# A convolution block on eight cores: the output projection as three f32r passes, and the block convolution one step later

## The chip, the cores and the metric

One Trainium2 chip, all 8 cores, one program. Each core takes half of the rows of one image, with one row more at the edge; the lower half is computed upside down, so that all cores run the same program on 128 x 64 x 512 outputs. The metric is the device time of the slowest core in microseconds (us). TensorE (PE in the rows; PEld is its weight load), VectorE (DVE), ScalarE (ACT) and GpSimd (POOL) compute, each in the order of its own program; SyncE (SP) issues every DMA, also in order. They wait for one another on semaphores only.

## The reference

```python
y = rmsnorm(x) * g                       # over the 128 channels, x is (4, 128, 128, 512)
a, b = split(w_in @ y + b_in)            # 2 x 256 channels
y = a * sigmoid(b)
y = silu(depthwise_conv_3x3(y) + b_dw)   # 256 channels, causal along the last axis
return x + w_out @ y + b_out
```

## The kernel before, in words

The work goes by pairs of rows: 1024 tokens, 33 fronts (input side) and 32 pairs (output side). The 256 gated channels are two halves of 128. Half 0 is convolved on TensorE ("the block convolution"): y0 is moved by DMA into yb, in which a partition holds one of 32 channels of a group and one of four places (2 rows x 2 phases), so that a 3x3 tap set becomes four 128x128 matrices for each of the four groups; the Silu of the result (zb) is moved back by DMA to z0. Half 1 is convolved on VectorE as nine taps accumulated in PSUM (p_tap), the first of them by ScalarE.

Input projection and block convolution run as three f32r passes: an fp32 value v is split into hi (a copy rounded to f32r) and lo = v - hi, and w_lo*v_hi + w_hi*v_hi + w_hi*v_lo is accumulated. The copies to hi (`xn_high`, `block_high`, L370, L402) are ScalarE's, the subtractions (`xn_low`, `block_low`, L317, L325) GpSimd's. The output projection (`project_out`, L714 and L716) multiplies plain fp32: two matmuls a row, each of them two records in the trace.

A step s of the loop treats front s of the input side, the taps and the block convolution of pair s - 2 and the output of pair s - 3. The order is written out by hand for each engine; a wait holds up all that stands behind it on the engine. TensorE: `project_b(s, 0)`, convolution of group 0, `project_a(s, 0)`, group 1, output row 0, `project_b(s, 1)`, group 2, `project_a(s, 1)`, group 3, output row 1, `sum_squares(s + 3)` (L655). ScalarE: tanh of half 0 (L382), Silu of group 0 (L414), `half_up` (L390, makes the sigmoid of the tanh), Silu of the taps (L436), Silu of group 1, `xn_high`, `square` (L361), tanh of half 1, Silu of group 2, `half_up`, `block_high`, Silu of group 3, the first tap (L425). VectorE: residual of row 1 (`add_residual`, L593), `mean_squares` (L535), taps 0 to 2 (L580), `gate0` (L547), tap 3, residual of row 0, taps 4 to 6, `gate1` (L562), tap 7. GpSimd: `normalise` (L310), `inverse_rms` (L302), `xn_low`, `block_low`.

PSUM's eight banks: p_b, p_a and p_tap have two each, p_o one, and p_blk's bank is shared: columns 0 to 255 take the block convolution, 256 to 511 (p_norm) the sums of squares. So an output row waits until the residual has read the row ahead of it (`o_ready`), the next group's convolution until Silu has read the last one (`zb_ready`), and the first group's convolution also until `mean_squares` has read p_norm (`ms_read`). Only near the end do the convolution and the odd output rows get the banks that the projections leave.

Of the kernel before, what the change touches and what calls it, by code (L numbers as in the profile page):

```python
# [7 lines left out]
HB = 2  # L8
ROWS = 2
PH = 2  # L10
Q = 32
G = 128 // Q
X_SLOTS, Y1_SLOTS, BLOCK_SLOTS = 9, 4, 3
# [5 lines left out]
def conv_block(nc, x, g_norm, w_in_t, b_in, w_dw, w_blk, b_dw, b_blk, w_out_t, b_out, out):  # L19
# [13 lines left out]
    STEPS = FRONTS + 3  # L33
# [23 lines left out]
    LAST_CONV = G * (PAIRS - 1)  # L57

    def conv_bank(n):
        return (p_blk[:, :], p_a[:, 0, :], p_a[:, 1, :], p_b[:, 0, :])[n - LAST_CONV if n > LAST_CONV else 0][:, 0:TB]  # L60

    TWO_OUT = ROWS * (PAIRS - 2)
# [24 lines left out]
    with ctx:  # L87
# [13 lines left out]
        win = sb("win", [128, 2 * HB * 128])  # L101
        win_hi = sb("win_hi", [128, 2 * HB * 128], f32r)
        win_lo = sb("win_lo", [128, 2 * HB * 128], f32r)
        wout = sb("wout", [128, HB, 128])
        wdw = sb("wdw", [128, KH * KW])
# [11 lines left out]
        xsq = sb("xsq", [128, 2, PT])  # L117
# [3 lines left out]
        rinv_b = sb("rinv_b", [128, 2, PT])  # L121
# [11 lines left out]
        z1 = sb("z1", [128, 2, ROWS, T])  # L133
        s1 = sb("s1", [128, 2, ROWS, PH, TB])
# [32 lines left out]
        first_done, tap_done, z1_ready = sem("first_done"), sem("tap_done"), sem("z1_ready")  # L167
        p_o_ready, o_ready = sem("p_o_ready"), sem("o_ready")
# [6 lines left out]
        def _(sp):  # L175
# [31 lines left out]
            def spread_rinv(m):  # L207
                if not valid(m, FRONTS):
                    return
                sp.wait_ge(rinv_out[m % 2], 16 * (m // 2 + 1))  # L210
                if m >= 2:
                    sp.wait_ge(xn_ready, m - 1)
                begin = first_token(m)
                sp.dma_start(rinv_b[:, m % 2, begin:],
                             rinv_dram[m % 2:m % 2 + 1, begin:].to_broadcast([128, PT - begin])
                             ).then_inc(rinv_in[m % 2], 16)
# [13 lines left out]
            def move_z(m):  # L230
                if not valid(m, PAIRS):
                    return
                sp.wait_ge(zb_ready, G * (m + 1))
                if m >= 2:
                    sp.wait_ge(p_o_ready, ROWS * (m - 1))
                for q in range(ROWS * PH):
                    sp.dma_start(z0[:, m % 2, q, :], zb[q * Q:(q + 1) * Q, m % 2, :, :]).then_inc(z_moved, 16)
# [11 lines left out]
            for dst, src in ((win[:, :], w_in_t), (g_sb[:, :], g_norm), (bin_sb[:, :], b_in),  # L249
                             (wdw[:, :], w_dw), (wblk[:, :, :], w_blk), (bdw_sb[:, :], b_dw), (bblk[:, :], b_blk),  # L250
                             (wout[:, :, :], w_out_t), (bout_sb[:, :], b_out)):
                sp.dma_start(dst, src).then_inc(weights_loaded, 16)
# [16 lines left out]
            for s in range(1, STEPS):  # L269
# [14 lines left out]
        def _(pool):  # L284
# [20 lines left out]
            def normalise(m):  # L305
                if not valid(m, FRONTS):
                    return
                pool.wait_ge(rinv_in[m % 2], 16 * (m // 2 + 1))
                pool.wait_ge(xn_lo_ready, m)
                nc.gpsimd.tensor_tensor(xn[:, :], front(m), rinv_b[:, m % 2, :], ALU.mult  # L310
                                        ).then_inc(xn_ready, 1)
# [16 lines left out]

            def blocks_low(dp):
# [16 lines left out]
            block_low(2)  # L346
            for s in range(3, STEPS):
                normalise(s + 1)
                inverse_rms(s + 2)
                xn_low(s + 1)  # L350
                block_low(s)

        @blk.scalar
        def _(act):
            def square(m):
                if not valid(m, FRONTS):
                    return
                act.wait_ge(x_loaded[m % X_SLOTS], 16 * (m // X_SLOTS + 1))
                if m >= 2:
                    act.wait_ge(ms_ready, m - 1)  # L360
                nc.scalar.activation(xsq[:, m % 2, first_token(m):], front(m), ACT.Square).then_inc(sq_ready, 1)  # L361
# [67 lines left out]
            def silu_taps(m):  # L429

                if not valid(m, PAIRS):
                    return
                act.wait_ge(tap_done, len(TAPS) * (m + 1))
                if m >= 2:
                    act.wait_ge(p_o_ready, ROWS * (m - 1))
                nc.scalar.activation(s1[:, m % 2, :, :, :], z1[:, m % 2, :, :].rearrange("p r (j t) -> p r t j", t=PH),  # L436
                                     ACT.Silu, bias=bdw_sb[:, 1:2]).then_inc(z1_ready, 1)
# [21 lines left out]
            blocks_high(1)  # L459
            first_tap(0)  # L460
            block_high(1)
            for s in range(2, STEPS):
                tanh(s, 0)
                silu_block(s - 2, 0)
                half_up(s, 0)
                silu_taps(s - 3)
                silu_block(s - 2, 1)
                xn_high(s + 1)
                square(s + 3)
                tanh(s, 1)  # L470
                silu_block(s - 2, 2)
                half_up(s, 1)
                block_high(s)
                silu_block(s - 2, 3)
                first_tap(s - 1)

        @blk.vector
        def _(dve):
# [8 lines left out]
            nc.vector.memset(xsq[:, 0, 0:T], 1.0)  # L487
# [7 lines left out]
            def prepare_weights():  # L495
                dve.wait_ge(weights_loaded, 16 * LOADS)
                link(nc.vector.tensor_scalar(bin_half[:, :], bin_sb[:, :], 0.5, None, ALU.mult))
                link(nc.vector.tensor_scalar(win[:, :], win[:, :], g_sb[:, 0:1], None, ALU.mult))
                link(nc.vector.tensor_copy(win_hi[:, :], win[:, :]))
                nc.vector.tensor_tensor(win_lo[:, :], win[:, :], win_hi[:, :].bitcast(fp32), ALU.subtract  # L500
                                        ).then_inc(win_ready, 1)

# [12 lines left out]
            def normalise(m):  # L515
# [4 lines left out]
                nc.vector.tensor_tensor(xn[:, begin:], front(m), rinv_b[:, m % 2, begin:], ALU.mult  # L520
# [44 lines left out]
            def tap(m, i):  # L565
# [9 lines left out]
                if i == len(TAPS) - 1:  # L575
                    after = z1[:, m % 2, :, :]
                    if m >= 2:
                        dve.wait_ge(z1_ready, m - 1)
# [5 lines left out]
                last.then_inc(tap_done, 1)  # L584

# [35 lines left out]
            for s in range(2, STEPS + 1):  # L621
                add_residual(s - 4, 1)
# [12 lines left out]
                tap(s - 2, 7)  # L635

        @blk.tensor
        def _(pe):
# [6 lines left out]
            def sum_squares(m):  # L645
# [6 lines left out]
                if m >= FAST + 1:  # L652
                    pe.wait_ge(zb_ready, G * (m - FAST))
                for a in range(128 // NQ):
                    last = nc.tensor.matmul(p_norm[NQ * a:NQ * (a + 1), :], ones[:, :],  # L655
                                            xsq[:, m % 2, CHUNK * a:CHUNK * (a + 1)], start=True, stop=True)
# [26 lines left out]
            def conv(m, g):  # L683
# [6 lines left out]
                if n > LAST_CONV:  # L690
# [3 lines left out]
                if g == 0:  # L694
                    pe.wait_ge(ms_read, min(m + FAST + 1, FRONTS))
# [8 lines left out]
            def project_out(m, r):  # L704
# [23 lines left out]
            for s in range(2, STEPS):  # L728
# [52 lines left out]
```

## Time and profile before

| | us |
|---|---|
| median of 3 runs (lowest to highest) | 557.02 (556.16 to 557.33) |
| the profiled execution: its time | 556.51 |
| the same: span of the slowest core | 554.7 |
| busy in that span: TensorE / VectorE / ScalarE / GpSimd | 515.1 / 486.6 / 372.3 / 277.6 |
| TensorE's granted clock, mean of that core | 0.981 |

The span runs from a core's first to its last instruction. Matmuls are pipelined, so that busy TensorE time also holds their overlap; the start of one record to the start of the next is what a pass costs in a stream. In the rows "<-" names who ended an idle time; a chain is followed back from the last instruction, and tells which piece of work could not have been shorter without the end coming earlier.

### The profile page before, as it was taken

The page shows a single profiled execution, that of the slowest core. Times are in us where ns is not written, and L with a number is a line of the kernel's source. Part 1 is how long each engine was busy: PE and PEld are TensorE (multiplying, and loading weights), DVE is VectorE, ACT ScalarE, POOL GpSimd, SP SyncE. Part 2 cuts the span into 40 slices and gives each one's busy share as a digit, 9 for nine tenths or more (in the row PEclk, how much of TensorE's full clock was granted, in tenths as well). Part 3 has the DMA queues.
Part 4 walks back from the last instruction along what each step waited for, and adds up shares of the span by engine and source line. Part 5 has one row for each costly group of instructions (what it writes and reads, how often), then busy time and mean ns, then how long its engine had stood idle before and what let it go on. Part 6 is the DMA issues. An engine that isn't in the chain of part 4 may idle for free.

```text
span 554.7 us, 8338 instructions; the slowest of 8 cores (552.2 to 554.7 us)
## 1 busy us (share of the span) xinstructions
PE 515.1 (93%) x2836; PEld 387.4 (70%) x2836; DVE 486.6 (88%) x520; ACT 372.3 (67%) x435; POOL 277.6 (50%) x140
## 2 busy tenths in 40 slices
PE   2464999999999999999999999999999999999995
PEld 0243777787778777777777777877777777877771
DVE  2675999999999999999999999999999999999994
ACT  3454777776776677776777677776777677766651
POOL 3344565446645555456546554556556554455110
PEclk9986999999999999999999999999999999999998
DMA  6363667677666767677676666776667778765433
GB/s 161 101 158 69 121 146 172 172 191 165 173 168 176 161 150 165 178 188 162 174 165 180 157 152 165 183 190 157 174 166 169 163 154 165 148 132 138 106 84 113
DMA packets 62573, 86.18 MB, mean 155 GB/s; under 512 B 15940, under 2 KB 49348, under 8 KB 62532
## 3 DMA queue, kind: packets, MB, share of 16 engines
q1 hardware_dynamic: 62532, 85.65, 64.3%
q8 instruction: 23, 0.38, 0.3%
q14 instruction: 18, 0.15, 0.1%
HBM read 34.50 MB, written 16.91 MB: 93 GB/s over the span
## 4 chain that ended last, share of the span: by engine, by line
PE 85%; DVE 5%; DMA 4%; POOL 2%; issue 2%; ACT 1%; SPq 0%; DVEq 0%; ACTq 0%; POOLq 0%
PE p_blk L699 31%; PE p_b L642 16%; PE p_a L642 15%; PE p_o L714 10%; PE p_o L716 9%; PE p_blk L655 3%; DVE p_tap L580 2%; DVE zb L510 1%; POOL rinv L302 1%; DMA rinv_b<-rinv_dram 1%; DMA ms_sb<-ms_row 1%; DMA rinv_dram<-rinv 1%; DMA yb<-y 1%; DMA xr<-x 1%; DVE y L547 0%
## 5 line engine op out<-in xcount | busy, mean ns | idle before, releaser
L580 DVE SCALAR_TENSOR_TENSOR p_tap<-y,wdw,p_tap 128x1024 f32<-128x1024 f32 (+1 forms) x240 | 290.2, 1215 | 7.3 <-ACT p_tap L425 2.0
L699 PE MATMUL p_blk<-yb_hi,block_lo 128*128 128x256 f32 x500 | 141.7, 283 | 8.6 <-POOL yb_lo L325 8.6
L699 PE MATMUL p_blk<-yb_hi,block_hi 128*128 128x256 f32 x500 | 141.8, 284 | 0.0
L699 PE MATMUL p_blk<-yb_lo,block_hi 128*128 128x256 f32 x500 | 141.5, 283 | 0.0
L325 POOL TENSOR_TENSOR yb_lo<-yb,yb_hi 128x1024 fp32r<-128x1024 f32 x33 | 72.0, 2183 | 121.5 <-ACT yb_hi L402 121.5
L382 ACT ACTIVATE sig<-p_b,bin_half 128x1024 f32<-128x1024 f32 (+1 forms) x66 | 72.8, 1104 | 63.0 <-PE p_b L642 63.0
L317 POOL TENSOR_TENSOR xn_lo<-xn,xn_hi 128x1024 fp32r<-128x1024 f32 x30 | 72.1, 2404 | 83.0 <-ACT xn_hi L370 83.0
L699 PEld LDWEIGHTS p_blk<-yb_hi,block_lo 128*128 128x128 f32 x500 | 95.3, 191 | 15.5 <-issue 8.5
L699 PEld LDWEIGHTS p_blk<-yb_hi,block_hi 128*128 128x128 f32 x500 | 95.0, 190 | 5.3
L699 PEld LDWEIGHTS p_blk<-yb_lo,block_hi 128*128 128x128 f32 x500 | 95.4, 191 | 0.0
L414 ACT ACTIVATE zb<-p_blk,bblk 128x256 f32<-128x256 f32 x125 | 59.3, 475 | 41.8 <-PE p_blk L699 40.3
L302 POOL TENSOR_TENSOR rinv<-ms_sb,neg_half 128x8 f32<-128x8 f32 x33 | 54.5, 1653 | 46.2 <-DMA ms_sb<-ms_row 46.2
L642 PE MATMUL p_b<-xn_hi,win_lo 128*128 128x512 f32 x130 | 67.9, 522 | 9.3 <-DVE xn_lo L526 5.8
L390 ACT ACTIVATE sig<-sig,half 128x1024 f32<-128x1024 f32 (+1 forms) x66 | 74.5, 1129 | 0.1
L310 POOL TENSOR_TENSOR xn<-xr,rinv_b 128x1024 f32<-128x1024 f32 x30 | 72.2, 2405 | 0.0
L593 DVE SCALAR_TENSOR_TENSOR xr<-p_o,bout_sb,xr 128x512 f32<-128x512 f32 x62 | 46.6, 751 | 27.7 <-PE p_o L716 27.7
L714 PE MATMUL p_o<-s,wout 128*128 128x512 f32 x124 | 66.6, 619 | 3.7 <-ACT s L436 3.7
L716 PE MATMUL p_o<-z,wout 128*128 128x512 f32 x124 | 63.7, 595 | 0.0
L425 ACT ACTIVATE p_tap<-y,wdw 128x1024 f32<-128x1024 f32 (+1 forms) x40 | 37.3, 944 | 33.3 <-DVE z L580 33.3
L642 PE MATMUL p_a<-xn_hi,win_lo 128*128 128x512 f32 x130 | 52.5, 404 | 0.9 <-DVE y L547 0.9
L642 PE MATMUL p_a<-xn_lo,win_hi 128*128 128x512 f32 x130 | 52.1, 401 | 0.0
L642 PE MATMUL p_a<-xn_hi,win_hi 128*128 128x512 f32 x130 | 52.0, 400 | 0.0
(66 smaller groups left out, 669.8 us busy)
## 6 DMA issues: line engine op xcount, KB each, us to landing
yb<-y SPq DMA_DIRECT2D x132, 128.0 KB, 3.6
xr<-x SPq DMA_DIRECT2D x32, 512.0 KB, 4.9
rinv_b<-rinv_dram SPq DMA_DIRECT2D x32, 512.0 KB, 4.9
z<-zb SPq DMA_DIRECT2D x128, 128.0 KB, 2.7
out<-xr SPq DMA_DIRECT2D x28, 512.0 KB, 3.5
out<-xr SPq DMA_DIRECT2D x8, 256.0 KB, 2.4
ms_sb<-ms_row SPq DMA_DIRECT2D x33, 4.0 KB
rinv_dram<-rinv SPq DMA_DIRECT2D x33, 4.0 KB, 2.6
```

What stands on the lines that cost most here:

```text
L302: nc.gpsimd.tensor_tensor(rinv[:, m % 2, :], ms_sb[:, m % 2, :], neg_half[:, :], ALU.pow).then_inc(rinv_ready, 1)
L310: nc.gpsimd.tensor_tensor(xn[:, :], front(m), rinv_b[:, m % 2, :], ALU.mult).then_inc(xn_ready, 1)
L317: nc.gpsimd.tensor_tensor(xn_lo[:, m % 2, :], xn[:, :], xn_hi[:, m % 2, :].bitcast(fp32), ALU.subtract).then_inc(xn_lo_ready, 1)
L325: nc.gpsimd.tensor_tensor(yb_lo[:, s, :, 1:1 + TB], yb[:, :, :], yb_hi[:, s, :, 1:1 + TB].bitcast(fp32), ALU.subtract).then_inc(yb_lo_read ...
L382: nc.scalar.activation(sig[:, h, first:, :], p_b[:, first:, :], ACT.Tanh, bias=bin_half[:, HB + h:HB + h + 1], scale=0.5).then_inc(tanh_re ...
L390: nc.scalar.activation(s, s, ACT.Identity, bias=half[:, 0:1], scale=0.5).then_inc(sig_ready, 1)
L414: nc.scalar.activation(zb[:, m % 2, g, :], conv_bank(n), ACT.Silu, bias=bblk[:, g:g + 1]).then_inc(zb_ready, 1)
L580: last = nc.vector.scalar_tensor_tensor(out=after[:, r:r + n, :], in0=y1[:, at:at + n, kw:kw + T], scalar=wdw[:, kh * KW + kw:kh * KW + kw ...
L642: ins = nc.tensor.matmul(psum, w, v, start=i == 0, stop=i == len(todo) - 1)
L699: last = nc.tensor.matmul(conv_bank(n), w[:, g, dp, dj, :], v[:, (m + dp) % BLOCK_SLOTS, g, dj:dj + TB], start=i == 0, stop=i == len(todo) ...
L714: nc.tensor.matmul(bank, wout[:, 1, :], s1[:, m % 2, r, :, :], start=True, stop=False)
L716: nc.tensor.matmul(bank, wout[:, 0, :], z0[:, m % 2, PH * r:PH * (r + 1), :], start=False, stop=True).then_inc(p_o_ready, 1)
```

## The change

The output projection becomes three f32r passes for each half of the channels, with w_out split once on VectorE ahead of step 2 (`prepare_wout`). Its operands are split in the loop: ScalarE copies s1 and z0 to s1_hi and z0_hi, GpSimd subtracts (the last pair's on VectorE). The block convolution of a pair comes three steps behind its front in place of two, the output four in place of three; the loop ends with the last front, and the remaining two pairs' convolutions and three pairs' outputs are written out behind it. To make room xsq, rinv_b, z1 and s1 lose their second buffer, win lies in s1, and yb has a fourth slot. The orders within a step are new on all engines.

```diff
@@ project_out
-                pe.wait_ge(z1_ready, m + 1)
+                pe.wait_ge(s1_lo_ready, m + 1)
...
-                nc.tensor.matmul(bank, wout[:, 1, :], s1[:, m % 2, r, :, :], start=True, stop=False)
-                pe.wait_ge(z_moved, Z_MOVES * (m + 1))
-                nc.tensor.matmul(bank, wout[:, 0, :], z0[:, m % 2, PH * r:PH * (r + 1), :], start=False, stop=True
-                                 ).then_inc(p_o_ready, 1)
+                for w, z in ((wout_lo, s1_hi), (wout_hi, s1_hi), (wout_hi, s1_lo)):
+                    nc.tensor.matmul(bank, w[:, 1, :], z[:, m % 2, r, :, :], start=w is wout_lo, stop=False)
+                pe.wait_ge(z0_lo_ready, m + 1)
+                for w, z in ((wout_lo, z0_hi), (wout_hi, z0_hi), (wout_hi, z0_lo)):
+                    last = nc.tensor.matmul(bank, w[:, 0, :], z[:, PH * r:PH * (r + 1), :], start=False,
+                                            stop=z is z0_lo)
+                last.then_inc(p_o_ready, 1)
@@ conv
-                    pe.wait_ge(ms_read, min(m + FAST + 1, FRONTS))
+                    pe.wait_ge(ms_read, min(m + FAST + 2, FRONTS))
@@ TensorE
-            for s in range(2, STEPS):
+            for s in range(2, FRONTS):
                 project_b(s, 0)
-                conv(s - 2, 0)
+                conv(s - 3, 0)
                 project_a(s, 0)
-                conv(s - 2, 1)
-                project_out(s - 3, 0)
+                conv(s - 3, 1)
                 project_b(s, 1)
-                conv(s - 2, 2)
+                conv(s - 3, 2)
                 project_a(s, 1)
-                conv(s - 2, 3)
-                project_out(s - 3, 1)
+                project_out(s - 4, 0)
+                conv(s - 3, 3)
+                project_out(s - 4, 1)
                 sum_squares(s + 3)
+            for m in (PAIRS - 2, PAIRS - 1):
+                for g in range(G):
+                    conv(m, g)
+                for r in range(ROWS):
+                    project_out(m - 1, r)
+            for r in range(ROWS):
+                project_out(PAIRS - 1, r)
@@ ScalarE
+            for s in range(2, FRONTS):
                 tanh(s, 0)
-                silu_block(s - 2, 0)
+                silu_block(s - 3, 0)
                 half_up(s, 0)
                 silu_taps(s - 3)
-                silu_block(s - 2, 1)
+                silu_block(s - 3, 1)
+                z0_high(s - 4)
                 xn_high(s + 1)
+                tanh(s, 1)
+                silu_block(s - 3, 2)
+                half_up(s, 1)
+                s1_high(s - 3)
                 square(s + 3)
-                tanh(s, 1)
-                silu_block(s - 2, 2)
-                half_up(s, 1)
+                silu_block(s - 3, 3)
                 block_high(s)
-                silu_block(s - 2, 3)
                 first_tap(s - 1)
@@ VectorE
+            prepare_wout()
+            for s in range(2, FRONTS):
+                add_residual(s - 5, 1)
                 if s > 2:
                     mean_squares(s + 2)
                 tap(s - 2, 0)
                 tap(s - 2, 1)
+                gate0(s)
                 tap(s - 2, 2)
-                gate0(s)
                 tap(s - 2, 3)
-                add_residual(s - 3, 0)
                 tap(s - 2, 4)
+                gate1(s)
                 tap(s - 2, 5)
+                add_residual(s - 4, 0)
                 tap(s - 2, 6)
-                gate1(s)
                 tap(s - 2, 7)
@@ GpSimd
+            for s in range(3, FRONTS + 1):
+                block_low(s - 1)
                 normalise(s + 1)
                 inverse_rms(s + 2)
+                z0_low(s - 4)
                 xn_low(s + 1)
-                block_low(s)
+                s1_low(s - 3)
+            z0_low(PAIRS - 2)
@@ SyncE
-                store(s - 4)
-                load(s + 4)
+                store(s - 5)
                 if s + 2 >= FAST:
                     send_rinv(s + 2)
                 move_y(s)
+                load(s + 4)
                 if s + 2 >= FAST:
                     spread_rinv(s + 2)
-                move_z(s - 2)
+                move_z(s - 3)
```

## Rows read from the trace of the kernel before

**Rows 1.** Busy time by stretch: us, busy by engine (instructions), TensorE's clock, DMA share, GB/s.

```profile
64.00:300.00 236.00, 235.93 (x1331) 179.09 (x1332) 217.59 (x221) 171.64 (x200) 131.34 (x62) 1.00 0.69 167
...
299.62:315.27 15.65, 15.65 (x89) 11.93 (x89) 14.38 (x16) 11.29 (x14) 8.65 (x5) 1.00 0.66 170
```

**Rows 2.** Chain of waits over one step: start, us, whose work, records.

```profile
299.49 1.58 PE p_b L642 x6
301.07 1.44 PE p_blk L699 x12
302.51 1.39 PE p_a L642 x6
303.89 1.48 PE p_blk L699 x12
305.37 1.00 PE p_o L714 x2
...
307.23 1.39 PE p_b L642 x6
308.62 1.43 PE p_blk L699 x12
310.05 1.38 PE p_a L642 x6
311.43 1.41 PE p_blk L699 x12
312.84 0.86 PE p_o L714 x2
...
314.56 0.57 PE p_blk L655 x8
```

**Rows 3.** VectorE's timeline in that step: start, us, work, idle time before and who ended it.

```profile
304.15 1.28 DVE L547 SCALAR_TENSOR_TENSOR y<-p_a,bin_sb,sig 128x1024 f32<-128x1024 f32 x1 [0.26 <-ACT sig L390]
...
307.26 0.75 DVE L593 SCALAR_TENSOR_TENSOR xr<-p_o,bout_sb,xr 128x512 f32<-128x512 f32 x1 [0.64 <-PE p_o L716]
307.93 3.93 DVE L580 SCALAR_TENSOR_TENSOR p_tap<-y,wdw,p_tap 128x1024 f32<-128x1024 f32 x3
311.77 1.41 DVE L562 SCALAR_TENSOR_TENSOR y<-p_a,bin_sb,sig 128x512 f32<-128x512 f32 x2
313.09 1.27 DVE L580 SCALAR_TENSOR_TENSOR z<-y,wdw,p_tap 128x1024 f32<-128x1024 f32 x1
314.60 0.75 DVE L593 SCALAR_TENSOR_TENSOR xr<-p_o,bout_sb,xr 128x512 f32<-128x512 f32 x1 [0.23 <-PE p_o L716]
315.27 0.41 DVE L535 TENSOR_SCALAR ms_row<-p_blk 128x256 f32<-128x256 f32 x1
```

**Rows 4.** ScalarE's timeline in that step.

```profile
302.92 1.14 ACT L390 ACTIVATE sig<-sig,half 128x1024 f32<-128x1024 f32 x1
...
305.41 0.47 ACT L414 ACTIVATE zb<-p_blk,bblk 128x256 f32<-128x256 f32 x1 [0.22 <-PE p_blk L699]
305.78 1.05 ACT L370 ACTIVATE xn_hi<-xn 128x1024 fp32r<-128x1024 f32 x1
306.73 1.05 ACT L361 ACTIVATE xsq<-xr 128x1024 f32<-128x1024 f32 x1
308.65 1.12 ACT L382 ACTIVATE sig<-p_b,bin_half 128x1024 f32<-128x1024 f32 x1 [0.88 <-PE p_b L642]
```

**Rows 5.** GpSimd's timeline at the start of step 2.

```profile
45.30 2.36 POOL L331 TENSOR_TENSOR block_lo<-zb,block_hi 128x1024 fp32r<-128x1024 f32 x1 [2.96 <-ACT block_hi L441]
...
47.61 2.18 POOL L325 TENSOR_TENSOR yb_lo<-yb,yb_hi 128x1024 fp32r<-128x1024 f32 x1
```

**Rows 6.** TensorE's timeline: two records behind an idle time, early and near the end.

```profile
64.07 0.64 PE L655 MATMUL p_blk<-xsq,ones 128*32 128x256 f32 x8 [1.34 <-ACT zb L414]
...
532.62 0.38 PE L699 MATMUL p_blk<-yb_hi,block_lo 128*128 128x256 f32 x1 [0.47 <-POOL yb_lo L325]
```

**Rows 7.** The builds of zb on VectorE: all of them (ns), and two in the chain of waits.

```profile
L510 DVE TENSOR_TENSOR zb<-eye,wblk x36: 269/280/2454, 14.3 to 43.8; 32x128 f32<-32x128 f32 x36
...
37.92 4.58 DVE zb L510 x2
```

**Rows 8.** Chain of waits over the whole span: two steps' first convolutions, 25 steps apart.

```profile
97.62 1.44 PE p_blk L699 x12
...
488.91 1.44 PE p_blk L699 x12
```

More of the change, by code:

```diff
@@ L12 @@
 G = 128 // Q
-X_SLOTS, Y1_SLOTS, BLOCK_SLOTS = 9, 4, 3
+X_SLOTS, Y1_SLOTS, BLOCK_SLOTS = 9, 4, 4
 FAST = 4
@@ L55, in first_token @@
         return PT - len(halves_of(m)) * T
-    LAST_CONV = G * (PAIRS - 1)
+    ROTATE = G * (PAIRS - 2)
     def conv_bank(n):
-        return (p_blk[:, :], p_a[:, 0, :], p_a[:, 1, :], p_b[:, 0, :])[n - LAST_CONV if n > LAST_CONV else 0][:, 0:TB]
-    TWO_OUT = ROWS * (PAIRS - 2)
+        banks = (p_blk[:, :], p_a[:, 0, :], p_a[:, 1, :], p_b[:, 0, :])
+        return banks[n % G if n > ROTATE else 0][:, 0:TB]
+    TWO_OUT = ROWS * (PAIRS - 3)
     def out_bank(n):
@@ L116, in conv_block @@
         xr = sb("xr", [128, X_ROWS, T])
-        xsq = sb("xsq", [128, 2, PT])
+        xsq = sb("xsq", [128, PT])
         ms_row = sb("ms_row", [128, 2, CHUNK])
@@ L120, in conv_block @@
         rinv = sb("rinv", [128, 2, TPP])
-        rinv_b = sb("rinv_b", [128, 2, PT])
+        rinv_b = sb("rinv_b", [128, PT])
         xn = sb("xn", [128, PT])
@@ L268, in _ @@
             spread_rinv(3)
-            for s in range(1, STEPS):
+            for s in range(1, FRONTS + 2):
                 if s + 2 >= FAST:
                     gather_ms(s + 2)
-                store(s - 4)
-                load(s + 4)
+                store(s - 5)
                 if s + 2 >= FAST:
@@ L276, in _ @@
                 move_y(s)
+                load(s + 4)
                 if s + 2 >= FAST:
                     spread_rinv(s + 2)
-                move_z(s - 2)
+                move_z(s - 3)
+            for m in range(PAIRS - 2, PAIRS):
+                store(m)
             for m in (PAIRS - 2, PAIRS - 1):
@@ L309, in normalise @@
                 pool.wait_ge(xn_lo_ready, m)
-                nc.gpsimd.tensor_tensor(xn[:, :], front(m), rinv_b[:, m % 2, :], ALU.mult
+                nc.gpsimd.tensor_tensor(xn[:, :], front(m), rinv_b[:, :], ALU.mult
                                         ).then_inc(xn_ready, 1)
@@ L327, in block_low, with s1_low, z0_low @@
                                         ).then_inc(yb_lo_ready, 1)
+            def s1_low(m):
+                if not valid(m, PAIRS):
+                    return
+                pool.wait_ge(s1_hi_ready, m + 1)
+                nc.gpsimd.tensor_tensor(s1_lo[:, m % 2, :, :, :], s1[:, :, :, :],
+                                        s1_hi[:, m % 2, :, :, :].bitcast(fp32), ALU.subtract
+                                        ).then_inc(s1_lo_ready, 1)
+            def z0_low(m):
+                if not valid(m, PAIRS):
+                    return
+                pool.wait_ge(z0_hi_ready, m + 1)
+                nc.gpsimd.tensor_tensor(z0_lo[:, :, :], z0[:, m % 2, :, :], z0_hi[:, :, :].bitcast(fp32), ALU.subtract
+                                        ).then_inc(z0_lo_ready, 1)
             def blocks_low(dp):
@@ L433, in silu_taps, with s1_high, z0_high @@
                 act.wait_ge(tap_done, len(TAPS) * (m + 1))
+                if m >= 1:
+                    act.wait_ge(s1_lo_ready, m)
+                nc.scalar.activation(s1[:, :, :, :], z1[:, :, :].rearrange("p r (j t) -> p r t j", t=PH),
+                                     ACT.Silu, bias=bdw_sb[:, 1:2]).then_inc(z1_ready, 1)
+            def s1_high(m):
+                if not valid(m, PAIRS):
+                    return
+                act.wait_ge(z1_ready, m + 1)
                 if m >= 2:
                     act.wait_ge(p_o_ready, ROWS * (m - 1))
-                nc.scalar.activation(s1[:, m % 2, :, :, :], z1[:, m % 2, :, :].rearrange("p r (j t) -> p r t j", t=PH),
-                                     ACT.Silu, bias=bdw_sb[:, 1:2]).then_inc(z1_ready, 1)
+                nc.scalar.activation(s1_hi[:, m % 2, :, :, :], s1[:, :, :, :], ACT.Copy).then_inc(s1_hi_ready, 1)
+            def z0_high(m):
+                if not valid(m, PAIRS):
+                    return
+                act.wait_ge(z_moved, Z_MOVES * (m + 1))
+                if m >= 1:
+                    act.wait_ge(p_o_ready, ROWS * m)
+                nc.scalar.activation(z0_hi[:, :, :], z0[:, m % 2, :, :], ACT.Copy).then_inc(z0_hi_ready, 1)
             def blocks_high(dp):
@@ L486, in _ @@
             nc.vector.memset(ones[:, :], 1.0)
-            nc.vector.memset(xsq[:, 0, 0:T], 1.0)
+            nc.vector.memset(xsq[:, 0:T], 1.0)
             nc.vector.memset(y0[:, 0, 0, :, :], 0.0)
@@ L519, in normalise @@
                 begin = first_token(m)
-                nc.vector.tensor_tensor(xn[:, begin:], front(m), rinv_b[:, m % 2, begin:], ALU.mult
+                nc.vector.tensor_tensor(xn[:, begin:], front(m), rinv_b[:, begin:], ALU.mult
                                         ).then_inc(xn_ready, 1)
@@ L575, in tap @@
                 if i == len(TAPS) - 1:
-                    after = z1[:, m % 2, :, :]
-                    if m >= 2:
-                        dve.wait_ge(z1_ready, m - 1)
+                    after = z1
+                    if m >= 1:
+                        dve.wait_ge(z1_ready, m)
                 for r, at, n in tap_runs(m, kh):
@@ L584, in tap, with s1_low, z0_low @@
                 last.then_inc(tap_done, 1)
+            def s1_low(m):
+                dve.wait_ge(s1_hi_ready, m + 1)
+                nc.vector.tensor_tensor(s1_lo[:, m % 2, :, :, :], s1[:, :, :, :],
+                                        s1_hi[:, m % 2, :, :, :].bitcast(fp32), ALU.subtract
+                                        ).then_inc(s1_lo_ready, 1)
+            def z0_low(m):
+                dve.wait_ge(z0_hi_ready, m + 1)
+                nc.vector.tensor_tensor(z0_lo[:, :, :], z0[:, m % 2, :, :], z0_hi[:, :, :].bitcast(fp32), ALU.subtract
+                                        ).then_inc(z0_lo_ready, 1)
             def add_residual(m, r):
@@ L626, in _ @@
                 tap(s - 2, 1)
+                gate0(s)
                 tap(s - 2, 2)
-                gate0(s)
                 tap(s - 2, 3)
-                add_residual(s - 3, 0)
                 tap(s - 2, 4)
+                gate1(s)
                 tap(s - 2, 5)
+                add_residual(s - 4, 0)
                 tap(s - 2, 6)
-                gate1(s)
                 tap(s - 2, 7)
+            add_residual(PAIRS - 4, 1)
+            for i in range(len(TAPS)):
+                tap(PAIRS - 1, i)
+                if i in (4, 6):
+                    add_residual(PAIRS - 3, (i - 4) // 2)
+            s1_low(PAIRS - 1)
+            add_residual(PAIRS - 2, 0)
+            add_residual(PAIRS - 2, 1)
+            z0_low(PAIRS - 1)
+            add_residual(PAIRS - 1, 0)
+            add_residual(PAIRS - 1, 1)
         @blk.tensor
@@ L651, in sum_squares @@
                     pe.wait_ge(ms_read, m)
-                if m >= FAST + 1:
-                    pe.wait_ge(zb_ready, G * (m - FAST))
+                if m >= FAST + 2:
+                    pe.wait_ge(zb_ready, G * (m - FAST - 1))
                 for a in range(128 // NQ):
                     last = nc.tensor.matmul(p_norm[NQ * a:NQ * (a + 1), :], ones[:, :],
-                                            xsq[:, m % 2, CHUNK * a:CHUNK * (a + 1)], start=True, stop=True)
+                                            xsq[:, CHUNK * a:CHUNK * (a + 1)], start=True, stop=True)
                 last.then_inc(ms_ready, 1)
```

70 lines of the change are left out of this document (48 added, 22 removed).

## The prediction

> **What bounds the kernel now.** I read the busy times by stretch first. One step, from one eviction of the mean squares to the next, lasts 15.65 us; TensorE is busy in all of it, VectorE 14.38, ScalarE 11.29, GpSimd 8.65, at granted clock 1.00, the upper level of 2.4 GHz [rows 1]. Then the chain of waits over the same step: the reader is to see that its pieces are all TensorE's and follow one another without a gap: projections of 1.58, 1.39, 1.39 and 1.38, convolutions of 1.44, 1.48, 1.43 and 1.41, the two output rows (307.23 - 305.37 = 1.86, 314.56 - 312.84 = 1.72) and 0.57 for the sum of squares, together 15.65 [rows 2]. Last VectorE's timeline: its waits are short, 0.26 for the sigmoid and 0.64 and 0.23 for the output rows [rows 3]. The last lies beside ScalarE's first tap, so VectorE and that tap alone would go round in 15.65 - 0.26 - 0.64 = 14.75. TensorE has no slack, VectorE 0.9.
>
> **What each engine's work becomes.** TensorE: an output row goes from four fp32 records (3.58 for both rows of a step) to six passes in the shape of a projection, 1.39; 2 x 1.39 = 2.78 saves 0.80, and 14.85 of own work is left. The six weight loads stand ahead of passes as a projection's do, so I cost them at nothing; the cover is the pass before. ScalarE gains two copies of 128x1024 like that of xn, which takes 0.95 from its start to the next one's [rows 4]: 11.29 + 1.90 = 13.2. GpSimd gains two subtractions like the 2.18 of yb_lo [rows 5]: 8.65 + 4.4 = 13.0. VectorE gains nothing in a step, SP's queue issues the same DMAs: its loads now stand behind the y moves but are due a step later, and its z moves, issued after the fourth block's Silu, land some 4 us before z0's copy. The buffers made single (xsq, rinv_b, z1, s1) wait for readers that ended over 2 us earlier. These cost nothing while that lead lasts. By busy time alone every engine would now fit in 14.85.
>
> **What the order makes of it.** The change also moves gate1 ahead of tap 5, the first residual behind it, and both output rows to the end of TensorE's step. I add up the rounds that must finish once per step.
>
> Ring A starts with the step's first convolution. Two convolutions and the projection between them: 1.44 + 1.39 + 1.48 = 4.31 [rows 2], and 0.04 to ScalarE (305.37 to 305.41). ScalarE then does in this order Silu of block 1 (0.37), z0's copy (0.95), xn's copy (0.95), the second tanh (1.12, of which the next instruction overlaps 0.10, as at the copies: 1.02), Silu of block 2 (0.37) and the second half_up, 1.23 from its start to the gate that it lets go (302.92 to 304.15): 4.89 [rows 3, 4]. VectorE then does gate1 (313.09 - 311.77 = 1.32), tap 5, the first residual (307.93 - 307.26 = 0.67), taps 6 and 7, the second residual (315.27 - 314.60 = 0.67) and the mean squares (0.41). A tap costs 1.32 ahead of another tap and 1.20 ahead of anything else: three take 3.93, and the gate behind them starts after 3.84 [rows 3]. With a handoff of 0.06 (estimate, between the 0.04 and 0.09 just seen) that is 1.32 + 1.20 + 0.67 + 1.32 + 1.20 + 0.67 + 0.41 + 0.06 = 6.85. The next convolution of block 0 waits for exactly this eviction, since p_norm is the other half of its bank. Ring A: 4.35 + 4.89 + 6.85 = 16.09.
>
> Ring B starts with the second output row, which needs p_o, and so the first row's residual: 1.39 + 0.57 for the sums + 1.58 for the first projection + 4.35 + 4.89, then gate1 1.32, tap 5 1.20, residual 0.75, handoff 0.06: 16.11. TensorE stands idle ahead of that row. The trace does not show the change's restart; the nearest row is a convolution after 0.47 idle, whose first record is 0.38 where a pitch is 1.44 / 12 = 0.12 [rows 6]: +0.26. I take **16.35 us a step**. From below 16.05 (no restart, handoffs at nothing), from above 16.65 (0.05 more at each of six handoffs): 0.4 to 1.0 over today's 15.65.
>
> So what is late next is VectorE's gate1. It starts about 10.8 us after the step's first projection, behind ScalarE's two copies; the first residual is queued behind it, the second output row waits for that with p_o, and behind that row wait the sums and the next step. Some 1.5 us a step of TensorE's idle time result. The clock is costed at nothing: after 1.34 us of such idle time TensorE ran on at 1.00 [rows 1, 6].
>
> **Head.** Step 2 has no convolution now, so TensorE does not wait there for a block's low half (today until 47.61 + 2.18 [rows 5]). VectorE becomes the head's path, and wout is split on it ahead of the first tap, beside two GpSimd subtractions of 2.36 and 2.18 [rows 5]. What the trace shows of such company: of 36 builds of zb, each reading two SBUF tensors, the median is 0.28, the longest 2.45, and two in succession took 4.58 beside GpSimd [rows 7]. The copy and the subtraction, held one after the other, would end at 47.66 and 49.8; with 0.4 for the last I take the first tap at 50.2. The lower end is no hold at all, 47.6. Then VectorE's step 2 is 13.3, step 3 14.05 (neither has a residual; no z0 copy), step 4 a full ring: 50.2 + 13.3 + 14.05 + 16.2 = 93.75 for the convolution that starts at 97.62 today [rows 8]: **-3.9**. Without the hold the first tap could follow at 47.6: -6.5.
>
> The Trainium skill, page "SBUF — State Buffer", section "Who interferes with whom", says that an instruction of VectorE with two SBUF inputs, or one in a two-port mode such as a copy, excludes a GpSimd instruction that reads SBUF, for the whole of it. By that rule the wout copy is held as well as its subtraction, 50.2 and -3.9; by the rows alone, which show no copy held, it may be the subtraction only, 48.2 and -5.9. By that rule the taps, with one SBUF input, are not held; the trace agrees, three in a row take 3.93 whatever GpSimd does.
>
> **Steady part.** From that convolution to the one at 488.91 lie 25 steps [rows 8]: 25 x 0.70 = **+17.5** (10 to 24). **Last steps.** Today 532.62 - 488.91 = 43.7 to the last block's first convolution [rows 6, 8]. Changed: two steps without the sums, 16.35 - 0.57 - 0.19 = 15.6 each, and one without xn's copy up to its end, 13.4: 44.6, **+0.9**. **Tail.** Today 554.7 - 532.62 = 22.1. Changed: two blocks of convolutions are left, 2 x 5.7, with two output rows and GpSimd's last z0 subtraction between (4.2): 15.6. Then Silu of the last block and of the taps (1.7), their copy and VectorE's subtraction (1.1 + 1.3), while the last z moves land (16.2 + 4.7 = 20.9), z0's copy and subtraction to 23.3, the last rows, some 3.0 between full and half clock, a residual 0.75 and a store 2.5: 29.5, **+7.4** (6 to 9).
>
> Sum: -3.9 + 17.5 + 0.9 + 7.4 = +21.9. The profiled execution has a span of 554.7 and a time of 556.5, 0.5 under the median of 557.0: span 576.6, time 578.4, **579 us** beside the median. Bounds: -6.5 + 10 + 0.4 + 6 = +10 (567) and -2.5 + 24 + 1.5 + 9 = +32 (589).
>
> **Rivals.** *TensorE stays the bound.* For it: today nothing else ever ends last in a step, and every engine's work fits in 14.85. It takes over if gate1 can start 1.5 us earlier, 9.3 after the first projection, say because blocks, tanh and copies overlap more on ScalarE than their pitches in rows 4 say. Then 14.9 a step (a step whose taps wrap round y1 is a little longer): -3.9 - 25 x 0.75 - 1.8 + 7.4 = -17: **540 us**, faster. Against it: ScalarE works in order, and each term is a measured distance between starts. Chance 0.12. *The rings are real but shorter by 0.7*, so that they just meet today's step: -3.9 + 0 + 0 + 7.4 = +3.5, **560 us**; needs every handoff and restart at nothing and 0.4 more. Chance 0.06. *GpSimd holds VectorE's gates and taps after all*, now that it is busy 13.0 of 16: a hold of one subtraction, 2.2, on the ring in each step gives 25 x 2.2 more, **634 us**; against it the unheld taps. Chance 0.02. The forecast: 0.80.
>
> **How the numbers follow.** 579 is the forecast's. Its own range, 567 to 589, holds some 0.74 of the whole; reaching down to 559 takes in the rival at 560 and leaves out the two far ones: 559 to 589, 0.8. A measurement of this kernel tells about 0.2% (1.1 us) from no change. Faster by more: 0.12 (the first rival). Within: 0.03 (half of the second rival, whose spread reaches down to today's time). Slower: 0.85.
>
> **What would show it.** Right: in mid-kernel the distance between mean-square evictions is near 16.35; waits of TensorE for VectorE's residual (over 1 us a step) and at the first convolution for the mean squares; VectorE's gate1 waiting about 1 us for ScalarE's half_up; the output passes near a projection's 0.40 each; the fifth step's convolution near 94. Wrong: a step near 14.9 with TensorE free of idle time, residuals that wait for the output rows as today, or taps over 1.3.

## The result and the profile after

The changed kernel took 585.18 us (median; 584.65 in the profiled execution, span 582.5) against 557.17 before in the same session: ratio 1.0498, 95% interval 1.0469 to 1.0527. It is slower, by 28 us; 579 (559 to 589) was predicted. One of the four executions ran in a slower state of the chip (615.08), as one did in each of runs 1, 7, 9 and 10; without it the median is 584.98, and the ratios, and the times of those runs below, leave such executions out.

The stretch from one mean-square eviction to the next, in the columns of [rows 1]:

```profile
309.46:325.87 16.41, 15.11 (x94) 12.62 (x93) 14.37 (x15) 12.99 (x16) 13.54 (x7) 1.00 0.63 161
```

The step grew from 15.65 to 16.41, and TensorE, busy in all of it before, now works 15.11. No engine is full. The chain of waits over the same step says what takes the time; it answers to [rows 2], and the first thing to see is that it leaves TensorE halfway:

```profile
308.71 1.60 PE p_b L732 x6
310.31 1.45 PE p_blk L791 x12
311.75 1.40 PE p_a L732 x6
313.15 1.46 PE p_blk L791 x12
...
315.00 1.04 ACT z_hi L482
316.05 0.85 issue
316.90 1.11 ACT sig L411
...
318.25 1.18 ACT sig L419
...
319.52 1.41 DVE y L629 x2
320.93 1.20 DVE p_tap L647
322.12 0.66 DVE xr L671
...
322.92 0.94 PE p_o L809 x3
323.86 0.69 PE p_o L812 x3
324.55 0.57 PE p_blk L745 x8
325.12 1.59 PE p_b L732 x6
```

Projection, convolution, projection, convolution; then ScalarE's z0 copy, xn's copy (the 0.85 called issue: ScalarE waits for nothing there, it works), the second tanh, its half_up; then VectorE's gate1, tap 5 and the first residual; then back to TensorE for the second output row. That is ring B of the prediction, link for link. 325.12 - 308.71 = 16.41; 16.35 was forecast. The restart that it took from an older row (0.26) is in the chain: the second output row takes 0.94 + 0.69 = 1.63 where 1.39 was counted without it, 0.24 more. The waits answer to [rows 3]: three groups of the list of waits (us in total, times, longest).

```profile
PE p_o L809 <- DVE xr L671: 36.8, 28, 1.3
...
DVE y L629 <- ACT sig L419: 29.5, 31, 1.3
...
PE p_blk L791 <- DVE ms_row L602: 6.8, 2, 5.6
```

TensorE waits for VectorE's residual 28 times, 1.3 each, and gate1 waits for half_up 31 times. The third line is the part that did not come as said: the wait of the first convolution for the mean squares happens twice, not in each step.

**Where the 27.8 us of span came from.** The step's first convolution that stood at 97.62 and 488.91 [rows 8] is now here:

```profile
96.83 1.44 PE p_blk L791 x12
...
506.96 1.43 PE p_blk L791 x12
```

Head 96.83 - 97.62 = -0.8 (predicted -3.9). The 25 steps: 410.13 - 391.29 = +18.8 (+17.5), 16.405 each. The last block but one starts its convolutions at 551.83, 44.87 later against 43.71 before, +1.2 (+0.9). From there to the end 30.67 against 22.08, +8.6 (+7.4). Together that is 5.9 more than the 21.9 forecast, 3.1 of it in the head.

**The head** shows where most of the miss lies. The chain of waits in step 3, then the granted clock by stretch:

```profile
62.19 0.43 DVE ms_row L602
...
62.76 2.90 PE p_blk L791 x12
65.65 2.56 PE p_a L732 x6
68.21 1.76 PE p_blk L791 x12
```

```profile
62.00:64.00 2.00, 1.25 (x6) 1.28 (x7) 1.09 (x3) 1.63 (x2) 0.75 (x2) 0.50 0.18 42
64.00:66.00 2.00, 2.00 (x10) 1.90 (x10) 1.97 (x2) 0.83 (x2) 2.00 (x1) 0.50 0.02 1
66.00:68.00 2.00, 2.00 (x6) 1.53 (x5) 0.14 (x1) 2.00 (x3) 1.70 (x2) 0.50 0.00 0
```

TensorE waits 5.61 us for the mean squares, then works at 0.50, the lower level of 1.2 GHz: 2.90 + 2.56 + 1.76 in place of the 1.45 + 1.40 + 1.46 of a step, 2.9 us on the path. On all eight cores part of the stretch from 62 to 68 ran below 1.00, while in the kernel before, whose wait there is the 1.34 of [rows 6], all eight ran at 1.00 from 58 to 68. On this core (core 1, the slowest) the last passes are slow too, behind the wait for z0's moves, copy and subtraction:

```profile
569.89 2.73 DMA z<-zb
572.64 1.07 ACT z_hi L482
573.73 1.24 DVE z_lo L661
575.01 1.65 PE p_o L812 x3
576.66 1.28 PE p_b L809 x3
577.94 1.29 PE p_b L812 x3
```

The last nine passes run 4.2 us, at a granted clock of 0.50 (three passes are 0.69 in the step above). They stand behind two waits, of 1.27 and 1.80 with three passes between. How long a wait is does not settle it: core 3, behind 1.29 and 1.75 in the same places, ran the same nine passes at 1.00, in 2.35 us; and this core ran on at 1.00 behind a wait of 3.25 in step 2, where the other seven cores ran part of the stretch from 52 to 56 below 1.00. What decides between them stays open.

### The profile page after: what moved, and what is told of

Its sections match the earlier page's. It is cut to its first block, busy times and chain, and to the rows that moved or that the text cites. A ratio compares the mean times of both kernels' runs of the same rounds, so it can differ in the third digit from the quotient of the medians.

```text
span 582.5 us, 8789 instructions; the slowest of 8 cores (579.9 to 582.5 us)
## 1 busy us (share of the span) xinstructions
PE 499.3 (86%) x2964; PEld 411.3 (71%) x2964; DVE 492.4 (85%) x524; ACT 425.6 (73%) x499; POOL 424.2 (73%) x202
## 4 chain that ended last, share of the span: by engine, by line
PE 44%; DVE 20%; ACT 17%; issue 9%; DMA 5%; POOL 2%; SPq 2%; ACTq 0%; DVEq 0%
PE p_blk L791 16%; PE p_b L732 8%; PE p_a L732 8%; DVE y L629 7%; DVE p_tap L647 7%; ACT sig L419 6%; ACT sig L411 5%; ACT z_hi L482 5%; PE p_o L809 5%; PE p_o L812 4%; DVE xr L671 3%; PE p_blk L745 3%; DMA rinv_b<-rinv_dram 2%; DMA z<-zb 1%; DVE zb L577 1%
## 5 line engine op out<-in xcount | busy, mean ns | idle before, releaser
L647 DVE SCALAR_TENSOR_TENSOR p_tap<-y,wdw,p_tap 128x1024 f32<-128x1024 f32 (+1 forms) x240 | 289.9, 1214 | 15.6 <-ACT p_tap L454 12.0
L791 PE MATMUL p_blk<-yb_hi,block_lo 128*128 128x256 f32 x488 | 138.4, 284 | 6.8 <-DVE ms_row L602 6.8
L791 PE MATMUL p_blk<-yb_hi,block_hi 128*128 128x256 f32 x488 | 138.4, 284 | 0.0
L791 PE MATMUL p_blk<-yb_lo,block_hi 128*128 128x256 f32 x488 | 138.0, 283 | 0.0
L353 POOL TENSOR_TENSOR z_lo<-z,z_hi 128x1024 fp32r<-128x1024 f32 x31 | 74.5, 2405 | 85.0 <-ACT z_hi L482 85.0
L791 PEld LDWEIGHTS p_blk<-yb_hi,block_lo 128*128 128x128 f32 x488 | 92.8, 190 | 14.9 <-issue 6.0
L345 POOL TENSOR_TENSOR s_lo<-s,s_hi 128x1024 fp32r<-128x1024 f32 x31 | 73.7, 2376 | 2.9 <-ACT s_hi L474 2.9
L314 POOL TENSOR_TENSOR rinv<-ms_sb,neg_half 128x8 f32<-128x8 f32 x33 | 55.3, 1676 | 22.1 <-DMA ms_sb<-ms_row 21.9
L629 DVE SCALAR_TENSOR_TENSOR y<-p_a,bin_sb,sig 128x512 f32<-128x512 f32 x65 | 45.9, 747 | 29.6 <-ACT sig L419 29.5
L732 PE MATMUL p_b<-xn_hi,win_lo 128*128 128x512 f32 x130 | 55.5, 427 | 9.6 <-DVE xn_lo L593 5.4
L809 PE MATMUL p_o<-s_hi,wout_lo 128*128 128x512 f32 x61 | 26.3, 432 | 39.3 <-DVE xr L671 36.8
L614 DVE SCALAR_TENSOR_TENSOR y<-p_a,bin_sb,sig 128x1024 f32<-128x1024 f32 (+1 forms) x33 | 41.8, 1267 | 16.4 <-ACT sig L419 12.9
```

The source lines that it names most:

```text
L345: nc.gpsimd.tensor_tensor(s1_lo[:, m % 2, :, :, :], s1[:, :, :, :], s1_hi[:, m % 2, :, :, :].bitcast(fp32), ALU.subtract).then_inc(s1_lo_r ...
L353: nc.gpsimd.tensor_tensor(z0_lo[:, :, :], z0[:, m % 2, :, :], z0_hi[:, :, :].bitcast(fp32), ALU.subtract).then_inc(z0_lo_ready, 1)
L629: nc.vector.scalar_tensor_tensor(out=y, in0=a, scalar=bin_sb[:, 1:2], in1=s, op0=ALU.add, op1=ALU.mult).then_inc(y1_ready, 1)
L647: last = nc.vector.scalar_tensor_tensor(out=after[:, r:r + n, :], in0=y1[:, at:at + n, kw:kw + T], scalar=wdw[:, kh * KW + kw:kh * KW + kw ...
L732: ins = nc.tensor.matmul(psum, w, v, start=i == 0, stop=i == len(todo) - 1)
L791: last = nc.tensor.matmul(conv_bank(n), w[:, g, dp, dj, :], v[:, (m + dp) % BLOCK_SLOTS, g, dj:dj + TB], start=i == 0, stop=i == len(todo) ...
```

## The experiments

The theory: the order of ScalarE and VectorE holds both rings at gate1. The rivals: the output bank alone; the added volume on ScalarE and GpSimd; the split itself. All edits are to the changed kernel. Steps are distances between mean-square evictions in mid-kernel; ratios are to the kernel before.

**1. Residual ahead of tap 5.**

```
                 gate1(s)
-                tap(s - 2, 5)
                 add_residual(s - 4, 0)
+                tap(s - 2, 5)
```

> Edit: VectorE does the first residual directly behind gate1, ahead of tap 5. Theory (two rings, both held by gate1's place behind ScalarE's copies): ring B loses one tap, 1.20, but ring A, which ends in the mean squares, still holds all of gate1, three taps and both residuals, 16.09 plus a restart of some 0.26. A step stays at 16.3 to 16.4 where the changed kernel has 16.41, time 582 to 586, and TensorE's wait moves from the second output row to the first convolution, which then waits for the mean squares. Rival (the output bank alone is the bound: row 1 waits for the residual of row 0): 1.2 less a step, 15.2, time near 551. Rival (added volume on ScalarE and GpSimd): no change, and no wait at the first convolution.

Measured: ratio 1.0536 [1.0501, 1.0572], step 16.49. TensorE's idle time in the step is now this, in its timeline:

```profile
313.48 0.36 PE L791 MATMUL p_blk<-yb_hi,block_lo 128*128 128x256 f32 x1 [1.04 <-DVE ms_row L602]
...
329.97 0.36 PE L791 MATMUL p_blk<-yb_hi,block_lo 128*128 128x256 f32 x1 [1.04 <-DVE ms_row L602]
```

Ring B is 1.2 shorter and nothing is won: the wait moves to the first convolution, as ring A says. The output bank alone is not the bound. Ring A measures 16.49 with its restart, 0.14 over the 16.35 worked out, and the time, 587.3, is 1.3 over the range expected.

**2. GpSimd's new subtractions cut to 8 of 256 columns.**

```
-  nc.gpsimd.tensor_tensor(s1_lo[:, m % 2, :, :, :], s1[:, :, :, :], ...
+  nc.gpsimd.tensor_tensor(s1_lo[:, m % 2, :, :, 0:8], s1[:, :, :, 0:8], ...
```

and z0_lo alike, with zeros written once at the start.

> Edit: GpSimd's two new subtractions do 8 of 256 columns of each row; the rest of the low halves of s1 and z0 is left out (zeros). GpSimd's busy time falls from 13.5 to about 9 a step. Theory (rings through TensorE, ScalarE and VectorE): neither ring has a GpSimd subtraction in it, so the step stays within 0.1 of 16.41; time 580 to 586 (the last steps' subtraction of z0 is on the end's path and gives 2 to 3 back). Rival (GpSimd's volume, or its company with VectorE, is what the step pays): the step falls by the added 4.4 or a part of it, back towards 15.65 or below; time 565 or less.

```profile
310.04:326.42 16.38, 15.09 (x94) 12.60 (x93) 14.37 (x16) 12.98 (x16) 9.07 (x7) 1.00 0.59 158
```

Ratio 1.0486 [1.0463, 1.051]. GpSimd's work fell from 13.54 to 9.07 and the step by 0.03. Neither the volume of the new subtractions nor their company costs a step more than that.

**3 and 4. The same cut on ScalarE, once inside the rings, once outside:** z0_high, then s1_high, each to 8 of 256 columns.

> Edit: ScalarE's copy of z0 does 8 of 256 columns of each row; the rest of z0's high half is left out (zeros). Theory: this copy lies in both rings between the second convolution and gate1, so gate1 comes earlier by up to 0.75; then gate1 waits for its projection on TensorE, whose record ends 0.70 before it starts today, and the gain ends there: 0.5 to 0.6 a step, 15.85, time near 570. Rival (ScalarE's volume): the same gain here as in the next run. Rival (GpSimd or the clock): no change in the step.

> Edit: ScalarE's copy of s1, the other new copy, does 8 of 256 columns of each row; the rest of s1's high half is left out (zeros). It takes the same time off ScalarE as the run before. Theory: this copy stands behind the second half_up, so it is in neither ring: step within 0.1 of 16.41, time 582 to 586. Rival (ScalarE's volume): the same gain as with z0's copy, about 0.5 to 0.75 a step, time near 567.

The stretches of one step, of the cut z0 copy and of the cut s1 copy:

```profile
303.64:319.55 15.91, 15.05 (x94) 12.56 (x93) 14.36 (x15) 12.25 (x16) 13.39 (x7) 1.00 0.65 168
```

```profile
309.95:326.32 16.37, 15.08 (x94) 12.59 (x93) 14.38 (x16) 12.14 (x16) 13.28 (x7) 1.00 0.58 158
```

Ratios 1.0259 [1.0232, 1.0285] and 1.0509 [1.0489, 1.0529]. ScalarE lost nearly the same time in both, 0.74 and 0.85; 0.50 of the step came back in the first, 0.04 in the second. It is the copy's place that costs. Where the gain of the first ended was not as expected: gate1 still waits 0.54 for half_up, since ScalarE's Silu of block 2 now waits for the third convolution. A warning on reading: this trace puts TensorE's wait down to GpSimd,

```profile
316.61 0.47 PE L810 MATMUL p_o<-s_hi,wout_lo 128*128 128x512 f32 x1 [0.85 <-POOL s_lo L345]
```

but the subtraction that ended there (314.17 + 2.38) is for the next block by the code (s1_low(s - 3) beside project_out(s - 4)); the residual ended at 315.72 + 0.74 = 316.46 and let the row go.

**5. Gate1 back ahead of tap 7.** VectorE's order alone: taps 0, 1, gate0, taps 2 to 5, first residual, tap 6, gate1, tap 7.

> Edit: VectorE's gate1 goes back to its old place ahead of tap 7, the first residual stands directly behind tap 5; nothing else. Theory (gate1's place holds both rings): both rings lose ScalarE's part. What is left is a shorter ring: TensorE from the first projection to the end of the first output row, 11.57 in the changed kernel's trace, a handoff of 0.1, residual 0.67, tap 6 1.20, gate1 1.32, tap 7 1.20, second residual 0.67, mean squares 0.41 and 0.14 to the next first convolution, less the 1.58 of the projection ahead of it: 15.7, with a restart 15.95. Time 566 to 573. Rival (place of the output rows in TensorE's order, or ScalarE's volume, is what costs): step unchanged at 16.4.

Measured: 565.96 us, ratio 1.0161 [1.0138, 1.0183], step 330.66 - 314.93 = 15.73. Moving one gate back gives 0.68 a step; the shorter ring stands in TensorE's timeline:

```profile
315.49 0.36 PE L791 MATMUL p_blk<-yb_hi,block_lo 128*128 128x256 f32 x1 [0.68 <-DVE ms_row L602]
```

**6. Three orders.** The same instructions:

```
 TensorE              ScalarE                 VectorE
 conv(s - 3, 2)       half_up(s, 0)           taps 0 to 2, gate0,
+project_out(s-4, 0)  +z0_high(s - 4)         taps 3 to 5, residual 0,
 project_a(s, 1)      silu_taps(s - 3)        tap 6, gate1, tap 7
-project_out(s-4, 0)  silu_block(s - 3, 1)
 conv(s - 3, 3)       -z0_high(s - 4)
```

> Edit: the same instructions in another order on three engines. VectorE as in the run before, gate0 one tap later; TensorE does the first output row ahead of the second half's projection; ScalarE copies z0 ahead of the taps' Silu. Theory: the ring left by the run before loses the projection that stood ahead of the output row, 1.39, so no ring is longer than TensorE's own 14.85: step 14.85 to 15.1, time 541 to 551, under the kernel before. Rival (split halves need more of ScalarE, GpSimd or VectorE than fits): a step over 15.65, time over 560.

```profile
303.52:318.46 14.94, 14.94 (x94) 12.49 (x93) 14.27 (x15) 12.87 (x16) 13.35 (x7) 1.00 0.69 177
```

Ratio 0.9828 [0.9792, 0.9864], 547.66 us: TensorE has no idle time left, ScalarE and GpSimd do the volume they did in the changed kernel, and the time is 9 us under the kernel before. The split fits; the order did not.

**7. TensorE kept busy ahead of step 3's first convolution**, by 22 matmuls with unused results.

```
+                for i in range(filler):
+                    nc.tensor.matmul(out_bank(0), win_hi[:, 0:128], win_lo[:, 0:2 * CHUNK], start=True, stop=True)
...
                 project_b(s, 0)
-                conv(s - 3, 0)
+                conv(s - 3, 0, filler=22 if s == 3 else 0)
```

> Edit: in step 3 TensorE does 22 matmuls more (128x512, into the output bank before its first use, results unused) in the 5.6 us in which it waits for the mean squares; they end before the wait does. Theory: the granted clock of 0.50 in the stretch from 62 to 68 follows from that idle time; with it filled, the convolution, projection and convolution behind it take 1.44, 1.39 and 1.46 in place of 2.90, 2.56 and 1.76: 2.9 less in the head, time near 582.3, step unchanged. Rival (the slow stretch has another cause, or VectorE decides there anyway): within 1 us of 585.2.

The chain of waits in the head:

```profile
56.85 2.58 PE p_b L732 x6
59.43 5.04 PE p_o L778 x22
64.47 1.44 PE p_blk L793 x12
65.90 1.39 PE p_a L732 x6
67.29 1.43 PE p_blk L793 x12
```

The three came at 1.44, 1.39 and 1.43, and all eight cores ran at 1.00 from 60 to 70: that TensorE's idle time made the stretch slow is shown. The time is 582.87, 2.1 under the changed kernel's and not 2.9, and the ratio, 1.0477 [1.0444, 1.051], overlaps that of the changed kernel, so that the gain in time is not settled. The trace has a reason for less than 2.9: on this core TensorE was slow already in the projection ahead (2.58), so the filling ended 1.7 later than the 62.76 at which the convolution had started.

**8. The fp32 output of before in the new stagger.** It leaves out the copies, the subtractions and the split of wout; s1 has its two buffers again.

```
-for w, z in ((wout_lo, s1_hi), (wout_hi, s1_hi), (wout_hi, s1_lo)):
-    nc.tensor.matmul(bank, w[:, 1, :], z[:, m % 2, r, :, :], ...
+nc.tensor.matmul(bank, wout[:, 1, :], s1[:, m % 2, r, :, :], start=True, stop=False)
```

and z0 alike.

> Edit: the changed kernel with the output projection of before (fp32 records on whole z0 and s1, two buffers of s1); the new stagger and all other places stay. It leaves out the two copies, the two subtractions and the wout split. Theory (the order costs, not the split): ScalarE's copy of z0 leaves both rings, which gave 0.5 a step when it alone was cut; the second output row in ring B gets 0.40 longer; 16.0 to 16.4 a step, time 572 to 582. Rival (the split is what costs): the step goes back to TensorE's own 15.65, time 556 to 562.

```profile
306.95:323.20 16.25, 15.72 (x90) 11.88 (x89) 14.37 (x16) 11.26 (x14) 8.61 (x5) 1.00 0.65 164
```

Ratio 1.0324 [1.03, 1.0348], 575.12 us. With the engines' loads of before, to 0.1 us, the step is 0.60 over that of before: TensorE works 15.72 of it and waits 0.53 for the residual ahead of the second output row. The new order costs, whatever the output's form.

**9. The three orders, with both idle stretches of the head filled.** 8 matmuls behind step 2's first projection, 16 ahead of step 3's first convolution.

> Edit: the three orders of the sixth run, with TensorE kept busy in its two idle stretches of the head: 8 matmuls more (128x512, results unused) behind the first projection of step 2 and 16 behind that of step 3. Theory: the records of 0.63 and 0.41 in those steps (0.39 and 0.28 at the upper clock) follow from idle time; with it filled, the first convolution and the projection behind it take 1.44 and 1.39 in place of 2.61 and 1.98, and the start of the convolution stays where VectorE sets it, near 63.4: 1.8 less in the head, step unchanged at 14.94, time 544 to 547. Rival (the head's VectorE takes the gain back): within 0.5 of the sixth run's 547.7.

Measured: 548.75 us, ratio 0.9824 [0.9783, 0.9866]: nothing won against run 6, and 1.75 over the range expected. The first filling stood in the wrong gap. TensorE's wait for gate0 is behind the second projection of the b half, and this timeline still has it, with a long record behind it (0.80, where a projection's first record takes 0.50 at the upper clock):

```profile
57.14 0.80 PE L732 MATMUL p_a<-xn_hi,win_lo 128*128 128x512 f32 x1 [4.78 <-DVE y L614]
```

The second filling came late behind that slow work: the first convolution started at 67.37 behind it, and at 63.44 in run 6. It was fast there (1.44), but the delay took the gain back.

**10. Without ScalarE's part of the three orders.**

> Edit: VectorE's and TensorE's orders of the sixth run, but ScalarE's as in the changed kernel, with z0's copy behind the Silu of the second block. Theory: the first output row then waits for z0's low half: from the end of the second convolution 0.4 for Silu, 1.05 for the copy, 2.4 for GpSimd's subtraction and a handoff, 3.95, where TensorE comes to that half of the row after 1.39 + 1.45 + 0.70 = 3.54: 0.4 and a restart of 0.26 a step; and round GpSimd go the first convolution to the second's end, Silu, copy, three subtractions and the block's low half, 4.35 + 0.4 + 1.05 + 3 x 2.4 + 2.2 = 15.2. A step of 15.3 to 15.6, time 555 to 565. Rival (ScalarE's order is free, VectorE and TensorE alone matter): 14.94, time near 547.

Ratio 1.0115 [1.0077, 1.0154], 563.5 us, step 315.69 - 300.13 = 15.56. TensorE's timeline shows the predicted wait inside the output row:

```profile
309.65 0.50 PE L812 MATMUL p_o<-z_hi,wout_lo 128*128 128x512 f32 x1 [0.48 <-POOL z_lo L353]
```

So ScalarE's order is not free: with the output row early, z0's copy must go early too.

**11. Both gaps, rightly placed**, 14 matmuls in each.

```
 project_b(s, 1)
+fill(14 if s == 2 else 0)
 conv(s - 3, 2)
```

> Edit: as the ninth run, but the first filling (14 matmuls, 3.2 us) now stands in the gap in which TensorE really waits for gate0, behind step 2's second projection of the b half (4.2 us in the sixth run's trace), and 14 in the gap ahead of the first convolution. Theory: with the gap filled TensorE is at the upper clock when step 3 begins, the filling ends before the mean squares come, and the first convolution, the projection and the next convolution take 1.44, 1.39 and 1.46; against the sixth run 1.8 less on its slowest core, none on the cores that ran at 1.00 there already; time 545 to 547. Rival (step 3's projections leave the gap too short, or VectorE takes it back): no difference from 547.7.

```profile
62.21 1.66 PE p_blk L791 x12
63.87 1.40 PE p_a L732 x6
65.27 1.44 PE p_blk L791 x12
```

545.08 us, ratio 0.9774 [0.9748, 0.9801]. The head runs at the upper clock, on all eight cores from 60 to 70; the interval overlaps that of run 6, so the 2.6 us between the medians are likely and not settled. This is the fastest version of the study, 2.3% under the kernel before.

## Why the prediction came close, and where it missed

- **The mechanism** held: ring B binds, 16.41 a step against 16.35, TensorE idle 1.3 ahead of the second output row, gate1 waiting 1.00 for half_up. Runs 1, 3, 4 and 5 each moved a part of it. The output passes took 0.39 to 0.43 in the mean, as a projection's.
- **Ring A** exists (run 1), but the expected sign of it, a wait for the mean squares in each step, was a mistake of reasoning: of two rings that share TensorE only the longer one waits in a steady state. The step above shows the slack: its mean squares end at 309.46 + 0.41 = 309.87, and its first convolution starts at 310.31, behind the projection.
- **The step that failed is "the clock is costed at nothing".** It was argued from a wait of 1.34 and held for the 1.3 of each step, at 1.00. It did not hold for the 5.61 of the head: +2.9 there. Without it the head would have been -3.7 against the -3.9 forecast, but by terms that offset one another: first tap 49.49 (50.2), step 3 14.5 without the 2.9 (14.05), step 4 16.66 (16.2). The fifth step's convolution came at 96.83, not near 94. The Trainium skill, page "TensorE: Matmul & The Clock Gate", section "What's actually happening", says that the half clock is the default and that activity lifts it; the head and runs 7 and 11 agree.
- **The tail** was mis-sized in one term: the last passes, put at 3.0 between full and half clock, took 4.22 at half clock on the slowest core, and 2.35 on core 3 at full clock. No run changes the clock there. Its other terms hold: convolutions to 15.68 behind their start (15.6), z moves landed at 20.8 (20.9), z0's low half at 23.1 (23.3).
- **The 25 steps** are 1.3 over, 0.055 each.
- **The split of wout** was held beside GpSimd as forecast, on VectorE's timeline here:

```profile
45.23 2.01 DVE L566 CAST wout_hi<-wout 128x256 fp32r<-128x256 f32 x1
47.27 2.29 DVE L567 TENSOR_TENSOR wout_lo<-wout,wout_hi 128x256 fp32r<-128x256 f32 x1
```

GpSimd's timeline beside it:

```profile
44.71 2.38 POOL L358 TENSOR_TENSOR block_lo<-zb,block_hi 128x1024 fp32r<-128x1024 f32 x1 [2.96 <-ACT block_hi L486]
47.03 2.25 POOL L337 TENSOR_TENSOR yb_lo<-yb,yb_hi 128x1024 fp32r<-128x1024 f32 x1
```

The copy ends 0.15 behind the first subtraction, and its own subtraction 0.28 behind the second. The like copy of win, with twice the elements, took 0.43 with GpSimd not in its way. So the copy was held as well, and of the two values weighed ahead, 50.2 and 48.2, the first is the nearer to the 49.49 measured. This agrees with the Trainium skill, page "SBUF — State Buffer", section "Who interferes with whom", by which a copy of VectorE in a two-port mode and a GpSimd instruction lock each other out for the whole of the one that was issued first. The taps of a step were not held: they stayed at 1.28.

- **The rivals**: TensorE did not stay the bound, though run 6 shows that its 14.9 a step was there to be had by another order; GpSimd held nothing in the steps (run 2).

## What to carry to other kernels

Where every engine's own work fits, add up the rounds that pass through several in-order engines: one step costs the longest round, and an instruction's place in it is worth more than its length (one copy cut short gave 0.50 in the ring, a like one 0.04 outside it). When work is taken off the bounding engine, re-order the others with it: the change and the three orders together gave 15.65 to 14.94, the change alone 16.41. And price TensorE's work behind each long wait at the lower clock as well, as a range and not a fixed cost, in the head and the tail above all.

## What the runs showed that was not expected

A long wait of TensorE can cost twice: 5.61 us of idle time, and behind it work at 0.50 that took 2.9 us longer, on the path. It need not: behind waits of like length one core ran on at 1.00 and another at 0.50. The 1.3 us of idle time in every step cost no clock, which stayed at 1.00 in each mid-kernel stretch shown here, with all eight cores at work; beside itself it cost the 0.24 of the restart.
